# A six-layer perceiver kernel: the last stage's fp32 products as float32r triples, and a later place for the ones rows

## The diff under test

In `fp4_stage` each fp32 product becomes three float32r products: high by high, high by low, low by high. The activations' parts UH and UL come from `norm_stage` with `parts`. A decoded weight unit goes to a ring of two raw buffers; ScalarE rounds it to a high part, GpSimd subtracts it for the low part. h is rounded by ScalarE and its low part taken by VectorE. Gate and up weights live in rings of three, down weights in rings of two. In `cross_attention_stage` the two DMAs of ones rows go out after key quarters 2 and 4 instead of before quarter 0, with a semaphore each, and TensorE's wait for the next group's key stacks asks for fewer quarters in turns 1 and 2. (Some semaphore declarations are left out.)

```diff
@@ -348,10 +348,6 @@
             load_quarter(sp, 0, 0)
             load_quarter(sp, 1, 1)
             sp.wait_ge(ones_set, 1)
-            for kst in KST:
-                sp.dma_start(kst[SPLIT:P, :, :].rearrange("p j (a n) -> p (j a) n", n=BANK),
-                             ones_row[SPLIT:P, :].unsqueeze(1).broadcast_to([P - SPLIT, GH * KBLK, BANK]))\
-                    .then_inc(k_ones, 16)
 
             for n in range(2 * INNER - 1):
                 kst, slot, r = KST[n // INNER], n % 2, n % INNER
@@ -363,6 +359,11 @@
                 if n == 0:
                     sp.wait_ge(q_mid_done, DC)
                     stack_queries(sp, QMID, 1)
+                if n in (INNER - 2, INNER):
+                    kst = KST[n // INNER]
+                    sp.dma_start(kst[SPLIT:P, :, :].rearrange("p j (a n) -> p (j a) n", n=BANK),
+                                 ones_row[SPLIT:P, :].unsqueeze(1).broadcast_to([P - SPLIT, GH * KBLK, BANK]))\
+                        .then_inc(k_ones[n // INNER], 16)
                 if n == INNER - 2:
                     load_values(0, 0)
                     load_slice(0, 0)
@@ -725,9 +726,11 @@
 
                 if has_next:
 
-                    quarters = (g + 1) * INNER + (INNER if not start else 2)
-                    for stacked in k_stacked:
-                        pe.wait_ge(stacked, STACKED // 2 * quarters)
+                    quarters = (2, 1) if not masked else (2, 2)
+                    if start:
+                        quarters = (1, 1)
+                    for stacked, more in zip(k_stacked, quarters):
+                        pe.wait_ge(stacked, STACKED * ((g + 1) * (INNER // 2) + more))
                 for pair in range(4):
                     tile = g * KT + it * 8 + 2 * pair
                     for i in range(2):
@@ -778,8 +781,9 @@
                             mm = first_score(it, j, q, blk)
                     mm.then_inc(first_scores, 1)
             turn_maxima(0)
-            pe.wait_ge(k_ones, 32)
+            pe.wait_ge(k_ones[0], 16)
             group(0, 0, True, True)
+            pe.wait_ge(k_ones[1], 16)
             with nc.tensor.Fori(0, GROUPS // 2 - 1) as pair:
                 group(pair * 2 + 1, 1, True)
                 group(pair * 2 + 2, 0, True)
@@ -2471,42 +2475,81 @@
...
+    RING = 3
+    HALF = PAIR // 2
+    pair_unit, down_unit, order = {}, {}, []
+    for m in range(-2, FC):
+        if m + 2 < FC:
+            pair_unit[m + 2] = len(order)
+            order.append(("pair", m + 2))
+        if m % 2 == 0 and m > -2 or m == -1:
+            c = 0 if m == -1 else m + 2
+            if c < FC:
+                down_unit[c // 2] = len(order)
+                order.append(("down", c // 2))
     with ExitStack() as ctx:
-        W = k.sb(ctx, "GUW", [P, FC, PAIR])
-        DW = k.sb(ctx, "DNW", [P, FC, D])
+        UH = k.sb(ctx, "f_UH", [P, DC, TOKENS], F32R)
+        UL = k.sb(ctx, "f_UL", [P, DC, TOKENS], F32R)
+        RAW = k.sb(ctx, "f_RAW", [P, 2, PAIR])
+        WH = k.sb(ctx, "GUH", [P, RING, PAIR], F32R)
+        WL = k.sb(ctx, "GUL", [P, RING, PAIR], F32R)
+        DH = k.sb(ctx, "DNH", [P, 2, PAIR], F32R)
+        DL = k.sb(ctx, "DNL", [P, 2, PAIR], F32R)
...
         SG = k.sb(ctx, "f_SG", [P, 2, TOKENS])
-        HT = k.sb(ctx, "f_HT", [P, FC, TOKENS])
+        H = k.sb(ctx, "f_H", [P, 2, TOKENS])
+        HH = k.sb(ctx, "f_HH", [P, RING, TOKENS], F32R)
+        HL = k.sb(ctx, "f_HL", [P, RING, TOKENS], F32R)
         SQ = k.sb(ctx, "f_SQ", [P, D])
         ssq = k.sb(ctx, "f_ssq", [P, TILES])
         root = k.sb(ctx, "f_root", [P, TILES])
         rinv = k.sb(ctx, "f_rinv", [P, TILES])
-        units = []
-
-        def decode(dve, words, scales, weights, n, done):
-            u = len(units)
-            units.append(n)
+
+        def width(u):
+            kind, n = order[u]
+            return PAIR if kind == "pair" else min(2, FC - 2 * n) * D
+
+        def parts_of(u):
+            kind, n = order[u]
+            cols = slice(0, width(u))
+            if kind == "pair":
+                return WH[:, n % RING, cols], WL[:, n % RING, cols]
+            return DH[:, n % 2, cols], DL[:, n % 2, cols]
+
+        def decode(dve, u):
+            kind, c = order[u]
+            n = width(u)
+            if kind == "pair":
+                words, scales = packed.words[:, c, :], packed.scales[:, c, :]
+            else:
+                cols = slice(2 * c * D, 2 * c * D + n)
+                words, scales = packed.down_words[:, cols], packed.down_scales[:, cols]
             mag, sign = MAG[:, u % 2, 0:n], SIGN[:, u % 2, 0:n]
             nc.vector.tensor_scalar(mag, words, shift[:, :], 0x0E00, ALU.logical_shift_left, ALU.bitwise_and)\
                 .then_inc(magnitude_taken, 1)
@@ -2516,17 +2559,25 @@
             dve.wait_ge(sign_taken, u + 1)
             nc.vector.tensor_tensor(mag, mag, sign, ALU.bitwise_or).then_inc(joined, 1)
             dve.wait_ge(joined, u + 1)
-            nc.vector.scalar_tensor_tensor(weights, mag.bitcast(mybir.dt.float16), 16384.0, scales,
-                                           ALU.mult, ALU.mult).then_inc(done, 1)
-
-        def decode_pair(dve, m):
-            decode(dve, packed.words[:, m, :], packed.scales[:, m, :], W[:, m, :], PAIR, decoded)
-
-        def decode_down(dve, c):
-            n = min(2, FC - c) * D
-            cols = slice(c * D, c * D + n)
-            decode(dve, packed.down_words[:, cols], packed.down_scales[:, cols],
-                   DW[:, :, :].rearrange("p c d -> p (c d)")[:, cols], n, down_decoded)
+            if u >= 2:
+                dve.wait_ge(low_cut, u - 1)
+            nc.vector.scalar_tensor_tensor(RAW[:, u % 2, 0:n], mag.bitcast(mybir.dt.float16), 16384.0, scales,
+                                           ALU.mult, ALU.mult).then_inc(decoded, 1)
+
+        def cut_high(act, u):
+            kind, n = order[u]
+            act.wait_ge(decoded, u + 1)
+            if kind == "pair" and n >= RING:
+                act.wait_ge(up_ready, n - RING + 1)
+            if kind == "down" and n >= 2:
+                act.wait_ge(down_used, 2 * (n - 1))
+            nc.scalar.copy(parts_of(u)[0], RAW[:, u % 2, 0:width(u)]).then_inc(high_cut, 1)
+
+        def cut_low(pool, u):
+            high, low = parts_of(u)
+            pool.wait_ge(high_cut, u + 1)
+            nc.gpsimd.tensor_tensor(low, RAW[:, u % 2, 0:width(u)], high.bitcast(F32), ALU.subtract)\
+                .then_inc(low_cut, 1)
 
         def first_decode(dve):
             dve.wait_ge(shift_chain, 1)
@@ -2539,12 +2590,12 @@
             dve.wait_ge(shift_chain, 4)
             dve.wait_ge(packed.loaded, 16)
             dve.wait_ge(packed.scales_loaded, 16)
-            decode_pair(dve, 0)
+            decode(dve, 0)
 
         def first_lane(pool):
             nc.gpsimd.iota(lane[:, :], [[0, 1]], base=0, channel_multiplier=1).then_inc(shift_chain, 1)
 
-        norm_stage(k, "n6_", lambda sp: None, first_decode, first_lane)
+        norm_stage(k, "n6_", lambda sp: None, first_decode, first_lane, parts=(UH, UL))
         block = ctx.enter_context(nc.Block())
 
         @block.sync
@@ -2554,24 +2605,37 @@
                 sp.dma_start(out[t // QT, (t % QT) * P:(t % QT + 1) * P, :], k.X[:, t, :]).then_inc(stored, 16)
             sp.wait_ge(stored, 16 * TILES)
 
+        @block.gpsimd
+        def _(pool):
+            for u in range(len(order)):
+                cut_low(pool, u)
+
         @block.vector
         def _(dve):
             def gate(m):
                 dve.wait_ge(gated, m + 1)
                 dve.wait_ge(up_ready, m + 1)
-                nc.vector.tensor_tensor(HT[:, m, :], SG[:, m % 2, :], ps[:, 2 * (m % 2) + 1, :], ALU.mult)\
+                nc.vector.tensor_tensor(H[:, m % 2, :], SG[:, m % 2, :], ps[:, 2 * (m % 2) + 1, :], ALU.mult)\
                     .then_inc(h_done, 1)
 
-            decode_pair(dve, 1)
+            def lower(m):
+                dve.wait_ge(h_high, m + 1)
+                if m >= RING:
+                    dve.wait_ge(down_used, m - RING + 1)
+                nc.vector.tensor_tensor(HL[:, m % RING, :], H[:, m % 2, :], HH[:, m % RING, :].bitcast(F32),
+                                        ALU.subtract).then_inc(h_low, 1)
+
+            decode(dve, pair_unit[1])
             dve.wait_ge(packed.down_loaded, 16)
             dve.wait_ge(packed.down_scales_loaded, 16)
-            decode_down(dve, 0)
+            decode(dve, down_unit[0])
             for m in range(FC):
                 gate(m)
                 if m + 2 < FC:
-                    decode_pair(dve, m + 2)
+                    decode(dve, pair_unit[m + 2])
+                lower(m)
                 if m % 2 == 0 and m + 2 < FC:
-                    decode_down(dve, m + 2)
+                    decode(dve, down_unit[m // 2 + 1])
             for t in range(TILES):
                 dve.wait_ge(rooted, t + 1)
```

(46 more changed lines are left out.)

## The computation

```python
# first layer: 16 heads of 32, causal, 4096 keys; q = layernorm(x), k = v = ctx
scores = einsum('bhqd,bhkd->bhqk', qh, kh) / sqrt(hd)
scores = where(ki <= qi, scores, -10000.0)     # qi = arange(256) + 4096 - 256
out = einsum('bhqk,bhkd->bhqd', softmax(scores), vh)
...
# last layer: x = layernorm(x), weights dequantised from 4-bit codes and fp16 scales
w_gu = _dequant_fp4(gate_up_packed, gate_up_scales, 128)    # [2 * 1408, 512]
w_down = _dequant_fp4(down_packed, down_scales, 128)        # [512, 1408]
gate_up = einsum('bsh,oh->bso', x, w_gu)
gate, up = gate_up[..., :1408], gate_up[..., 1408:]
h = silu(gate) * up
y = einsum('bsi,hi->bsh', h, w_down)
return y / sqrt(mean(y * y, axis=-1) + 1e-6)
```

## The kernel as it stood

| | |
|---|---|
| median of three runs | 1430.95 us |
| the profiled execution | 1428.32 us, its span 1426.6 us |
| TensorE busy (matmul) | 1187.7 us, 83% |
| VectorE busy | 879.4 us, 62% |
| ScalarE busy | 580.9 us, 41% |
| GpSimd busy | 432.0 us, 30% |
| bytes moved by DMA | 146.78 MB |

### Its profile

How to read it: one execution, slowest core, us unless ns; L and a number is a source line. 1 busy time by engine, 2 the same in 40 slices (tenths; PEclk the granted TensorE clock), 3 DMA queues, 4 the chain that set the end, 5 groups by cost and what they waited for, 6 DMA issues and landing times. The chain is left out here.

```text
span 1426.6 us, 24464 instructions
## 1 busy us (share of the span) xinstructions
PE 1187.7 (83%) x8247; PEld 673.1 (47%) x8250; DVE 879.4 (62%) x1312; ACT 580.9 (41%) x706; POOL 432.0 (30%) x231
## 2 busy tenths in 40 slices
PE   1889989898899997598885575499999698887998
PEld 0244545454455554244553222278888443653443
DVE  3977767677677762484766448366767517666442
ACT  1066656566576564354322054243556110531001
POOL 3366867586677675003600000100000210000000
PEclk9999999999999998799557887799999799999999
DMA  9745555455543112422300000245544305000000
GB/s 223 198 139 164 159 155 155 130 160 147 156 146 111 47 39 87 202 93 71 101 30 0 11 20 0 109 160 203 176 155 169 119 0 244 3 1 1 1 0 30
DMA packets 78017, 146.78 MB, mean 103 GB/s; under 512 B 10736, under 2 KB 48624, under 8 KB 72304
## 3 DMA queue, kind: packets, MB, share of 16 engines
q1 hardware_dynamic: 75568, 144.32, 31.5%
q10 hardware_dynamic: 2368, 1.31, 0.5%
HBM read 115.71 MB, written 1.05 MB: 82 GB/s over the span
## 5 line engine op out<-in xcount | busy, mean ns | idle before, releaser
L515 DVE TENSOR_REDUCE MX<-ps 128x512 f32 x448 | 293.8, 690 | 116.9 <-PE ps L670 96.0
L438 POOL TENSOR_TENSOR PS<-PR 128x1024 f32<-128x1024 f32 x128 | 302.1, 2375 | 135.9 <-ACT PR L577 135.2
L577 ACT ACTIVATE PR<-ps 128x1024 f32<-128x1024 f32 x256 | 251.8, 1023 | 147.1 <-PE ps L695 124.1
L670 PE MATMUL ps<-KST,QST 96*128 96x512 bf16 (+1 forms) x448 | 163.6, 396 | 27.0 <-issue 9.3
L695 PE MATMUL ps<-QST,KST 128*128 (+1 forms) x1024 | 164.0, 280 | 2.7 <-ACT PR L577 2.1
L708 PE MATMUL ps<-PR,V 128*32 128x256 f32 x2048 | 137.2, 385 | 0.0
L695 PEld LDWEIGHTS ps<-QST,KST 128*128 (+1 forms) x1024 | 100.2, 99 | 51.4 <-issue 11.3
L1783 ACT CAST HIGH<-RAW 128x2048 fp32r<-128x2048 f32 x31 | 59.2, 1911 | 85.8 <-PE ps L1729 50.4
L670 PEld LDWEIGHTS ps<-KST,QST 96*128 (+1 forms) x448 | 44.5, 99 | 90.7 <-issue 55.2
L1848 DVE TENSOR_TENSOR LOW<-RAW,HIGH 128x2048 fp32r<-128x2048 f32 x31 | 71.1, 2292 | 24.0 <-ACT HIGH L1783 24.0
L708 PEld LDWEIGHTS ps<-PR,V 128*32 128x32 f32 x2048 | 54.3, 109 | 64.5 <-issue 36.2
(11 more groups left out here) (358 smaller groups left out, 1951.8 us busy)
## 6 DMA issues: line engine op xcount, KB each, us to landing
KF<-in_ctx_t SPq DMA_DIRECT2D x32, 512.0 KB, 4.0
V<-in_ctx_v SPq DMA_DIRECT2D x64, 256.0 KB, 2.9
RAW<-in_mem_t SPq DMA_DIRECT2D x16, 1024.0 KB, 4.8
RAW<-in_mem SPq DMA_DIRECT2D x16, 1024.0 KB, 4.8
KST<-KHI SPq DMA_DIRECT2D x252, 64.0 KB, 2.0
ABS<-in_ternary SPq DMA_DIRECT2D x24, 512.0 KB, 4.5
KST<-KMID SPq DMA_DIRECT2D x128, 64.0 KB, 2.2
XN<-in_ternary SPq DMA_DIRECT2D x12, 512.0 KB, 3.5
```

What stands on the lines that cost most here:

```text
L438: nc.gpsimd.tensor_tensor(PS[:, i, :], PR[:, 2 * (i % 2), :], PR[:, 2 * (i % 2) + 1, :], ALU.add)\
L515: nc.vector.reduce_max(MX[:, j, q, bass.ds(2 * it + blk, 1)], ps[:, ROW_BANK[n], :], AX_X).then_inc(row_maxed, 1)
L577: nc.scalar.activation(PR[:, i % 4, :].rearrange("p (a n) -> p a n", a=2), ps[:, 2 * (i % 2):2 * (i % 2) + 2, :], ACT.Exp).then_inc(probs_ ...
L670: mm = nc.tensor.matmul(ps[:, bank, :], QST[0:SPLIT, bass.ds(g, 1), j, q * P:(q + 1) * P].rearrange("p g t -> p (g t)"), kst[0:SPLIT, j, b ...
```

## On the chip

| | before | after |
|---|---|---|
| median, first measurement | 1431.57 us (4 runs) | 1407.61 us (1406.34 to 1411.77, 4 runs) |
| profiled execution's span | 1426.6 us | 1405.2 us |
| VectorE busy | 879.4 us | 915.2 us |
| GpSimd busy | 432.0 us | 473.1 us |

The account below looks back on a forecast made before the run. The prediction took the last stage to be bound by TensorE. From 1430.95 us it took off 15 (last stage), 7 (head) and 5 (key wait): about 1404 us, 8 times in 10 between 1393 and 1414.

Parts of the forecast that it names:

- TensorE's time in the last stage: Last stage: 396 float32r matmuls at 0.225 us cost about 89 us instead of 113 us for fp32 passes, minus 24 us.
- The stage's longer start: Start of the last stage: VectorE's subtractions, ScalarE's rounding copy, GpSimd's first low part and a waiting down step add about 6 us.
- GpSimd's subtractions beside VectorE: Last stage's rounds: GpSimd's 16.5 low parts may slow VectorE, 5.8 us of work against 8.1 us of matmuls; charged 3 us.
- The forecast's own way to a slower kernel: GpSimd locks VectorE out, eleven rounds take 12 us, not 10.3; ones rows eat the head's gain: about 1445 us; slower 0.03.
- The head: First scores wait behind 2 MB of ones rows, about 9 us to read; sending them later gives 7 us.
- The key wait: TensorE's wait on key stacks, now split by quarter, cost 8.3 us over seven groups; 5 us come back.
- the forecast 15 us for the last stage: Net gain in the last stage: minus 24 us of matmuls, against about 6 us at the start and 3 us in rounds.
- its 12 us for the first layer: Gain ahead of the last stage: 7 us from later ones rows at the head and 5 us from the key wait.

## Looking back

### Why the prediction was right, and where it missed

The forecast was 1404 us, from 1393 to 1414 us; measured were 1407.6 and, on another chip, 1409.5 us. The total is right partly by luck. The last stage gave less than half of what was forecast for it, a relaxed wait in the first layer gave more, and a range 21 us wide took the rest.

**Main cause of the outcome.** Of the 21.4 us by which the profiled span shrank, 14.9 us were made before the last stage began and 6.5 us in it. With the first layer's part alone the median was 10.1 us lower (the profiled span, of an unusually fast run, 15.3 us), with the last stage's part alone 6.7 us (7.7 us). The largest single piece is TensorE's relaxed wait for the next group's key stacks: alone it took the kernel from 1428.7 to 1419.7 us, and cut six of the first layer's eight head groups (1 to 6) from 376.4 to 363.5 us together. The change of the matmuls' kind comes second, since most of TensorE's 22 us were lost again to VectorE and the stage's start.

**TensorE's time in the last stage: right.** Minus 24 us was forecast from 0.225 us for a float32r matmul against two fp32 passes of 0.429 us. At full clock they came every 0.227 to 0.233 us, so 396 take about 91 us instead of 113 us: minus 22 to 23 us.

**The stage's longer start: size near, one cause not foreseen.** Plus 6 us was forecast, for subtractions and copies on VectorE, ScalarE and GpSimd. The first down step came 28.6 us after the stage's first instruction instead of 24.1 us, although TensorE's matmuls ahead of it need 2.8 us less at full clock: about 7 us. Of these, 2.3 us lie ahead of the first product and 1.65 us are the wait for the first low part of a weight. Most of the rest is clock, which the forecast did not have: TensorE had sat idle for 4.18 us ahead of the first product, its granted clock was 0.50, that is 1.2 GHz, until about 1302 us, and 13 matmuls took 0.43 us or more instead of 0.23 us. The kernel before, idle for 1.91 us in the same place, ran its first matmuls at full clock.

**GpSimd's subtractions beside VectorE: mechanism right, size wrong.** Here the forecast failed: it saw that VectorE's steps get longer while GpSimd works, and charged 3 us. A round is one chunk of 128 hidden units, from one down step to the next. Between the first and the tenth down step nine rounds took 82.5 us; at TensorE's pace of 8.26 us they would take 74.3 us, so 8 us were lost. With GpSimd silent and the subtraction left out (ScalarE copies the low parts instead) the rounds took 75.5 us, and the whole stage 113.3 us instead of 123.3 us. Beside GpSimd's subtractions VectorE's decode steps, over the whole stage, were longer: the OR of magnitude and sign took 19.1 us and not 11.1 us, the shift that gives the magnitude 14.5 us and not 5.3 us, and VectorE was busy for 94.1 us and not 70.6 us.

The forecast set VectorE's work of 5.8 us a round against TensorE's 8.1 us and took the rest for slack. But VectorE lost about 2 us more a round, and its steps are a loop with waits in it: decode, rounding copy on ScalarE, silu behind it in the same queue, h, the next decode, h's low part, down step. This loop took 9.0 us a round, more than TensorE's 8.26 us. TensorE waited 5.9 us in all for the low part of h, 3.2 us of it once, and its clock dropped again behind that wait. The forecast's own way to a slower kernel, in which GpSimd locks VectorE out, thus came true in kind, with 9.0 us a round and not 12; its own terms, 5.8 us and one and a half low parts of 2.17 us, sum to 9.1 us.

The Trainium skill, page "SBUF — State Buffer", section "Who interferes with whom", states that VectorE and GpSimd share a pair of SBUF ports as an exclusive lock, which a VectorE instruction with two SBUF inputs or in a two-port mode contends for, and that "Issue order, not op shape, decides who blocks." The trace agrees: an OR issued 0.3 us after GpSimd's 2.49 us subtraction lasted 2.70 us instead of 0.69 us, while the product of silu and up, which has one input in PSUM, took 0.69 us throughout. So handing the subtraction to GpSimd saved VectorE nothing: with the subtraction on VectorE itself (20.3 us of work) it was busy for 89.9 us of the stage, and the stage took 122.4 us.

**The head: first step right, most of the gain given back.** Forecast was minus 7 us for moving 2 MB of ones rows from ahead of the queries. The first scores did begin 7.0 us earlier (27.92 against 34.92 us). But group 0's first row score, whose wait asks for key quarter 5 (counted from 0), ran at 73.85 us instead of 75.52 us, after waiting 4.84 us for the key stack. SyncE's DMA queue had hardly a gap there, and the ones rows now stood between key quarters in it. Behind the first of the two DMAs the issue of values and ternary weights took longer: the queue had been 4.2 us ahead of the kernel before (37.09 against 41.27 us) and began quarter 3 at 43.55 us against 42.87 us. Behind the second, the copies of quarter 5 took 8.95 us to issue (60.72 us on) instead of about 4.95 us. In five kernels with the late ones rows the turn of the maxima that opens group 1 came at 129.4 to 133.2 us, in three with the early ones at 134.4 to 136.1 us: on average some 4 us kept of the 7.

**The key wait: under-sized.** Forecast were 5 us of the 8.3 us that the waits showed. About 9 us came back (1428.7 to 1419.7 us with this edit alone). The term was too small because it took only a part of the recorded waits, and they cost more than their recorded length: with the edit alone TensorE's busy time in groups 1 to 6 also fell by 3.6 us, for the same matmuls, at a mean granted clock of 0.98 instead of 0.97. How much of that is the wait's doing is open, as the kernel in which only the last stage was changed, with the old wait, also had a clock of 0.98 there and took 370.5 us.

In sum, the forecast 15 us for the last stage was 6.5 us; its 12 us for the first layer were 14.9 us in the trace of the whole change and 10.1 us by the median of that part alone; and the difference stayed within the range.

### What to carry to other kernels

When work is given to GpSimd while VectorE is busy on SBUF operands, count it on VectorE as well: read in the trace how long VectorE's steps last beside GpSimd's, and set the sum against the slack of each round. An engine with a quarter of its time free can still hold up the bottleneck through ordered queues, as VectorE did here by way of ScalarE's rounding copy with the silu behind it; add up the loop, and not the share. A wait for "all of the next group's data" where a turn needs a part of it is worth looking for first: one such wait gave at least as much here (9.0 us) as a rewritten stage (6.7 us).

### What the runs showed of the hardware

A VectorE step of 0.48 to 0.69 us beside a GpSimd subtraction of 2.4 us took up to 2.70 us, and one of 1.23 us up to 3.27 us, while PSUM reads of VectorE kept their 0.69 us. The same subtraction of 128x1024 values takes VectorE 1.23 us and GpSimd 2.4 to 2.8 us, and in the stage's 16.5 units GpSimd's made VectorE's steps 23.5 us longer, while VectorE's own took it 20.3 us. From start to start a float32r matmul of 512 columns took 0.23 us at the full clock and 0.43 us at half, one fp32 pass 0.43 us at full clock. TensorE's clock was at half after 4.18 us idle, and dropped again after a wait of 3.22 us. A DMA of 1 MB of ones rows in the queue ahead of eight 64 KB copies went with an issue of 8.95 us for them instead of 4.95 us.
